# Last stage of an audio tower block: semaphore waits, interleaved merges, and the order of routing and gating

## What was changed

- TensorE: waits that a later or earlier wait already implies are left out (`loaded`, `r_copied.before`, `w_copied.before`, `yT0_copied`, `he_ready` and others).
- Merge c is done in halves: its first six products, then six of d alternating with the last six of c, then the last six of d; ScalarE copies by halves.
- transpose_y and route come before the gate's last parts; the routing products go to banks 6 and 5 behind column T.
- ScalarE: copies of y's transpose and squash move ahead; exp_routes stands beside exp_gate.
- VectorE: routing logits and ranks before the gate's logits, state before the gate's weights, then delta_out and remainder ahead of the second weighing; expert 0 is added sooner.

```diff
         u12_ready, u12_copied = signal("u12_ready"), signal("u12_copied")
-        p1b_ready, p1b_copied = signal("p1b_ready"), signal("p1b_copied")
-        u12b_ready, u12b_copied = signal("u12b_ready"), signal("u12b_copied")
+        p1b_ready, p1b_copied = signal("p1b_ready", 2), signal("p1b_copied", 2)
+        u12b_ready, u12b_copied = signal("u12b_ready", 2), signal("u12b_copied", 2)
         vb_ready = signal("vb_ready")
...
                         pe.wait_ge(*pa_loaded[s].now(n // 2))
-                        pe.wait_ge(*r_copied.before(n))
                         pe.wait_ge(*d_ready.before(n))
...
                 def merge_a(n):
-                    pe.wait_ge(loaded, 1)
                     pe.wait_ge(*kk_copied.now(n))
...
                 def merge_b(n, s):
-                    pe.wait_ge(loaded, 1)
                     pe.wait_ge(*p1_copied.now(n))
...
 
-                def merge_c(n):
-                    pe.wait_ge(loaded, 1)
+                def inner_c(m):
+                    return pe.matmul(bank[m // 6][DH:P, (m % 6) * DH:(m % 6 + 1) * DH],
+                                     ATM[0:DH, m, P + DH:2 * P], TL[0:DH, m, :], start=True, stop=True, skip_group_check=True)
+
+                def inner_d(m, s):
+                    return pe.matmul(bank[m // 6][0:DH, (m % 6) * DH:(m % 6 + 1) * DH],
+                                     P1B[DH:P, m, :], UF[s][DH:P, m, DH:P], start=True, stop=True, skip_group_check=True)
+
+                def merge_c_first(n):
                     pe.wait_ge(*u12_copied.now(n))
-                    for m in range(NM):
-                        mm = pe.matmul(bank[m // 6][DH:P, (m % 6) * DH:(m % 6 + 1) * DH],
-                                       ATM[0:DH, m, P + DH:2 * P], TL[0:DH, m, :], start=True, stop=True, skip_group_check=True)
+                    for m in range(NM // 2):
+                        mm = inner_c(m)
                     mm.then_inc(p1b_ready.sem, 1)
 
-                def merge_d(n, s):
-                    pe.wait_ge(loaded, 1)
+                def merge_cd(n, s):
+                    pe.wait_ge(*p1b_copied.now(n, 1))
+                    for m in range(NM // 2):
+                        md = inner_d(m, s)
+                        mc = inner_c(m + NM // 2)
+                    md.then_inc(u12b_ready.sem, 1)
+                    mc.then_inc(p1b_ready.sem, 1)
+
+                def merge_d_last(n, s):
                     pe.wait_ge(*p1b_copied.now(n))
-                    for m in range(NM):
-                        mm = pe.matmul(bank[m // 6][0:DH, (m % 6) * DH:(m % 6 + 1) * DH],
-                                       P1B[DH:P, m, :], UF[s][DH:P, m, DH:P], start=True, stop=True, skip_group_check=True)
+                    for m in range(NM // 2, NM):
+                        mm = inner_d(m, s)
                     mm.then_inc(u12b_ready.sem, 1)
...
                     if b == 0:
-                        if n > 1:
-                            pe.wait_ge(*yT0_copied.now(n - 2))
                         pe.wait_ge(*vb_ready.now(n))
                         pe.wait_ge(*u12b_copied.now(n))
-                        pe.wait_ge(*w_copied.before(n))
                     else:
-                        pe.wait_ge(*s_copied.now(n, b))
                         pe.wait_ge(*r_copied.now(n, b))
...
                 def transpose_stats(it):
-                    pe.wait_ge(*mean_ready.now(it))
+                    if it:
+                        pe.wait_ge(*h2_ready.before(it))
+                    else:
+                        pe.wait_ge(*mean_ready.now(it))
                     pe.wait_ge(*std_ready.now(it))
-                    pe.wait_ge(*h2_ready.before(it))
                     for b in range(BLK):
...
                     if m == 0:
-                        pe.wait_ge(*pb_loaded[s].now(it // 2))
-                        pe.wait_ge(*h2_ready.before(it))
+                        pe.wait_ge(*mean_ready.now(it))
                     elif m == 1:
...
                 def project_out(it):
-                    pe.wait_ge(*onT0_copied.now(it))
                     pe.wait_ge(*onT1_copied.now(it))
...
                     pe.wait_ge(*y_ready.now(e))
-                    pe.wait_ge(*w_copied.now(min(e + 1, NB - 1)))
-                    pe.wait_ge(*he_ready.before(e))
                     for a in range(HALF):
...
                 def route(e, s):
-                    pe.wait_ge(*yT0_copied.now(e))
                     pe.wait_ge(*yT1_copied.now(e))
                     for a in range(HALF):
                         for b in range(BLK):
-                            mm = pe.matmul(bank[5][b * SC:(b + 1) * SC, 0:P], router[:, a, :], YT[s][:, a, b * P:(b + 1) * P],
+                            mm = pe.matmul(bank[6][b * SC:(b + 1) * SC, T:T + P], router[:, a, :], YT[s][:, a, b * P:(b + 1) * P],
                                            start=(a == 0), stop=(a == HALF - 1), skip_group_check=True)
                     mm.then_inc(z_ready.sem, 1)
 
                 def match_anchors(e):
-                    pe.wait_ge(loaded, 1)
                     pe.wait_ge(*q_ready.now(e))
-                    pe.matmul(bank[5][:, P:P + BLK * NE], qT[:, :], anchors[:, :, :].rearrange("p b e -> p (b e)"),
+                    pe.matmul(bank[5][:, T:T + BLK * NE], qT[:, :], anchors[:, :, :].rearrange("p b e -> p (b e)"),
                               start=True, stop=True, skip_group_check=True).then_inc(match_ready.sem, 1)
 
                 def hidden(e, s, k):
                     if k:
                         pe.wait_ge(*he_ready.now(e, k))
-                    else:
-                        pe.wait_ge(*he_ready.before(e))
                     for a in range(HALF):
                         mm = pe.matmul(bank[6][:, 0:T], w1e[:, a, k, :], YT[s][:, a, :], start=(a == 0), stop=(a == HALF - 1))
                     mm.then_inc(hid_ready.sem, 1)
 
                 def expert_out(e, k, b):
-                    pe.wait_ge(*he_ready.now(e, k + 1))
-                    pe.wait_ge(*(acc_done.now(e, BLK * (k - 1) + max(b + 1, 2)) if k else acc_done.now(e - 1, BLK * (NE - 1) + max(b + 1, 2))))
+                    if b == 0 and k == NE - 1:
+                        pe.wait_ge(*he_ready.now(e, k + 1))
+                    if b == 0:
+                        pe.wait_ge(*(acc_done.now(e, BLK * (k - 1) + 2) if k else acc_done.now(e - 1, BLK * (NE - 1) + 2)))
+                    elif b == 2:
+                        pe.wait_ge(*(acc_done.now(e, BLK * k) if k else acc_done.now(e - 1, BLK * NE)))
                     pe.matmul(expert_bank(b), HE[k % 2][:, b * P:(b + 1) * P], w2e[:, k, :], start=True, stop=True)\
...
                         expert_out(f, 5, 0)
-                    if 0 <= n < NB:
-                        merge_c(n)
+                    if 0 <= e < NB:
+                        transpose_y(e)
+                    if 0 <= n < NB:
+                        merge_c_first(n)
                     if 0 <= it < NB:
                         gate_x(it, it % 2, 3)
+                    if 0 <= n < NB:
+                        merge_cd(n, n % 2)
+                    if 0 <= e < NB:
+                        route(e, e % 2)
+                    if 0 <= it < NB:
                         gate_s(it, 1)
                     if 0 <= f < NB:
                         expert_out(f, 5, 1)
                     if 0 <= n < NB:
-                        merge_d(n, n % 2)
-                    if 0 <= e < NB:
-                        transpose_y(e)
+                        merge_d_last(n, n % 2)
                     if 0 <= it < NB:
                         gate_out(it)
+                    if 0 <= e < NB:
+                        match_anchors(e)
                     if 0 <= n < NB:
                         updates(n, n % 2, 0)
                     if 0 <= it < NB:
                         fold_gate(it)
                     if 0 <= e < NB:
-                        route(e, e % 2)
+                        hidden(e, e % 2, 0)
                     if 0 <= n < NB:
                         state_update(n, n % 2, 0)
-                    if 0 <= e < NB:
-                        hidden(e, e % 2, 0)
-                        match_anchors(e)
-                    if 0 <= n < NB:
                         outputs(n, 0)
                     if 0 <= f < NB:
                         expert_out(f, 5, 2)
                     if 0 <= n < NB:
                         kb_state(n, n % 2, 1)
                     if 0 <= e < NB:
+                        hidden(e, e % 2, 1)
                         expert_out(e, 0, 0)
                         expert_out(e, 0, 1)
-                        hidden(e, e % 2, 1)
                     if 0 <= n < NB:
...
 
-                def copy_merge_c(n):
-                    act.wait_ge(*p1b_ready.now(n))
-                    copy(P1B[DH:P, 0:6, :], blocks(0, slice(DH, P), DH))
-                    copy(P1B[DH:P, 6:NM, :], blocks(1, slice(DH, P), DH)).then_inc(p1b_copied.sem, 1)
-
```

(109 more changed lines are left out.)

## The program it belongs to

```python
# delta rule, per head, chunks of 32: A = tril(kb k^T, -1); T = inv(I + A); state S
u, w = T @ v, T @ kb
o = q @ S + tril(q @ k^T) @ (u - w @ S);  S = S + k^T @ (u - w @ S)
# gate over four branches
logits = gelu(concat(x, branch_stats) @ mlp_w1 + b1) @ mlp_w2 + b2
w = softmax(logits / temp)                     # per head, 4 branches
o = w0 * fir_short + w1 * fir_long + w2 * delta_out + w3 * v
h = h + rmsnorm(o) @ Wo
# experts, on y = layernorm(h)
q = tanh((y @ router) / 0.3); logits = -(6 - q @ anchors) * 0.5 / temp
top two of six -> softmax -> expert_weights
h = h + sum_e expert_weights[e] * gelu(y @ w1[e]) @ w2[e]
```

## The kernel as it stood

| | us |
|---|---|
| median of 3 | 2450.05 (2447.44 to 2452.71) |
| the profiled execution's own time | 2473.14 |
| span of the profile | 2471.4 |
| busy: TensorE, weight load | 2295.2, 1661.9 |
| busy: VectorE, ScalarE, GpSimd | 1856.7, 1364.0, 555.5 |

### One profiled run, no edit

The page is one execution under the profiler, slowest core; times in us unless marked ns, Lnnn a source line. Parts: engine busy times, 40 slices in busy tenths (PEclk is TensorE's granted clock), DMA queues, the critical chain, the costliest instruction groups (busy, mean ns, idle before and its releaser), DMA issues.

```text
span 2471.4 us, 54259 instructions
## 1 busy us (share of the span) xinstructions
PE 2295.2 (93%) x20796; PEld 1661.9 (67%) x20796; DVE 1856.7 (75%) x5111; ACT 1364.0 (55%) x2694; POOL 555.5 (22%) x413
## 2 busy tenths in 40 slices
PE   6999999999799789999999999999999999999997
PEld 4666666666588566766666666666666667666665
DVE  5999999999597357766777767776776567666765
ACT  4888888888434245445544554455445554455453
POOL 1444444444300011111111111111111111111111
PEclk9999999999768589999999999999999999999999
DMA  3777776777778512322233223222232223222300
GB/s 95 234 243 240 237 242 223 245 237 237 270 271 328 200 62 67 124 75 68 68 127 103 69 68 109 88 75 68 90 107 100 68 73 124 75 68 68 125 21 19
DMA packets 224300, 334.49 MB, mean 135 GB/s; under 512 B 113870, under 2 KB 190766, under 8 KB 215342
## 3 DMA queue, kind: packets, MB, share of 16 engines
q1 hardware_dynamic: 219726, 309.01, 38.1%
q10 hardware_dynamic: 2304, 12.58, 1.2%
q0 software_dynamic: 2016, 9.44, 1.0%
HBM read 191.66 MB, written 164.23 MB: 144 GB/s over the span
## 4 chain that ended last, share of the span: by engine, by line
PE 47%; DVE 9%; ACT 8%; issue 3%; POOL 0%; DVEq 0%
PE bank L1669 8%; PE bank L1663 7%; PE bank L1589 6%; PE bank L1476 4%; PE bank L1627 4%; PE bank L1550 3%; PE bank L1566 2%; PE bank L1509 2%; PE bank L1517 2%; DVE c L2069 2%; ACT L1851 2%; ACT L1802 2%; ACT L1797 2%; PE bank L1596 1%; PE bank L1487 1%
## 5 line engine op out<-in xcount | busy, mean ns | idle before, releaser
L2104 DVE SCALAR_TENSOR_TENSOR v_all<-bank,we,v_all 128x256 f32<-128x256 f32 x576 | 265.1, 476 | 181.3 <-PE bank L1669 176.1
L1669 PE MATMUL bank<-w2e,HE 128*128 128x256 f32 x1152 | 332.4, 397 | 31.7 <-DVE v_all L2104 27.0
L739 DVE SCALAR_TENSOR_TENSOR Y<-bank,convw,Y 128x383 f32<-128x383 f32 (+2 forms) x576 | 330.5, 602 | 3.1 <-ACT Y L627 2.7
L1663 PE MATMUL bank<-v_all,w1e 128*128 128x384 f32 x768 | 285.6, 494 | 0.5 <-ACT HE L1802 0.5
L445 PE MATMUL bank<-pb,wqkv 128*128 128x384 f32 x768 | 282.1, 491 | 1.8 <-DVE Y L739 1.8
L1669 PEld LDWEIGHTS bank<-w2e,HE 128*128 128x128 f32 x1152 | 191.9, 190 | 88.9 <-ACT HE L1802 34.6
L1802 ACT ACTIVATE HE<-bank 128x384 f32<-128x384 f32 x192 | 94.1, 490 | 223.7 <-PE bank L1663 222.6
L1589 PE MATMUL bank<-v_all,w1g 128*128 128x384 f32 x512 | 193.6, 501 | 2.0
L1663 PEld LDWEIGHTS bank<-v_all,w1e 128*128 128x128 f32 x768 | 136.3, 190 | 75.1 <-issue 19.6
L1780 ACT ACTIVATE first_stage<-bank 32x384 f32<-32x384 f32 (+1 forms) x192 | 88.7, 478 | 165.2 <-PE bank L1576 126.3
L445 PEld LDWEIGHTS bank<-pb,wqkv 128*128 128x128 f32 x768 | 132.0, 191 | 60.9 <-DVE Y L739 8.1
(11 more groups left out here) (217 smaller groups left out, 5248.6 us busy)
## 6 DMA issues: line engine op xcount, KB each, us to landing
packa<-pa SPq DMA_DIRECT2D x32, 1932.0 KB, 6.2
v_all<-packa SPq DMA_DIRECT2D x32, 1932.0 KB, 8.2
packb<-pb SPq DMA_DIRECT2D x32, 768.0 KB, 6.5
v_all<-packb SPq DMA_DIRECT2D x32, 768.0 KB, 10.3
toeplitz<-taps SPq DMA_DIRECT2D x128, 190.0 KB, 5.4
toep<-toeplitz SPq DMA_DIRECT2D x32, 760.0 KB, 7.5
packb<-fsk SPq DMA_DIRECT2D x32, 384.0 KB, 3.1
first_stage<-fl SPq DMA_DIRECT2D x32, 384.0 KB, 8.7
```

The costliest lines, as they stand in the source:

```text
L739: dve.scalar_tensor_tensor(out=Y[:, j, lag:T], in0=proj_bank[j][:, 0:T - lag], scalar=convw[:, j, CK - 1 - lag:CK - lag], in1=Y[:, j, lag: ...
L1663: mm = pe.matmul(bank[6][:, 0:T], w1e[:, a, k, :], YT[s][:, a, :], start=(a == 0), stop=(a == HALF - 1))
L1669: pe.matmul(expert_bank(b), HE[k % 2][:, b * P:(b + 1) * P], w2e[:, k, :], start=True, stop=True)\
L2104: dve.scalar_tensor_tensor(out=HA[s][:, b, :], in0=expert_bank(b), scalar=we[s][:, b, k:k + 1], in1=HA[s][:, b, :], op0=ALU.mult, op1=ALU. ...
```

## Measured

The edit saved 2.8% of the run time.

The changed kernel takes 2384.95 us (median of 4, 2374.67 to 2394.91) where the kernel before takes 2451.38 us: a ratio of 0.9718, 95% interval 0.9679 to 0.9756, that is 66 us less, with 60 to 79 us inside the interval.

A forecast was written before the change was run, and what follows sets the result against it. The prediction took TensorE to bound the steady last stage; 1.6 us of shorter waits plus 0.5 us from alternating merges gave 2.1 us a step, times 31 steps 65 us, hence 2385 us, range 2366 to 2410.

The forecast's parts named there:

- all shorter waits: TensorE's three waits on VectorE's results, some 1.9 us in a step, forecast to shrink by 1.6 us.
- TensorE sets the step, and it waits for VectorE only: Steady last stage: TensorE busy 48.03 of about 50 us; VectorE's order stands behind all three waits, 1.97 us idle.
- The waits shrink by 1.6 us: Expert matmul, first kb_state and first q_state wait some 1.9 us a step, all on the path; 1.6 us gained.
- About 0.3 us of waits left, next to the second product with the state: Counting VectorE's new order through with the old durations leaves about 0.3 us a step, next to q_state.
- The routing falls into VectorE's idle time: Ranking and logits start ahead of the gate's end, falling into VectorE's 3.85 us idle before the gate's fold.
- A quarter to a half of 1.54 us from alternating opposite corners: Merges c and d, 1.54 us each: interleaving halves on opposite corners should overlap 0.4 to 0.8 us, taken as 0.5.
- Waits that are already satisfied are worth nothing: TensorE's waits left out by the change were satisfied already, so the forecast gave them nothing.
- The sum of 2.1 us times 31: 1.6 us from waits plus 0.5 from merges a step, times 31 steps: 65 us, giving 2385 us.
- a new wait of 0.7 us: Possible new wait in the step under the changed order; the forecast then gave 2405 us.
- The other side, ScalarE's order making TensorE wait over 2.1 us a step: Squash, four short copies and two gelus ahead of gate_out and updates: 2460 us; chance of slower by over 0.2% 0.05.
- this relieves a follower only: ScalarE runs both exponentials under one table load; the forecast held that this relieves only a follower.

## Review

### Why the prediction was right, and where its steps were off

The forecast was 2385 us, in a range of 2366 to 2410 us; measured were 2384.95 us, against 2451.38 us before. The main cause is VectorE's new order in the second half of the step, together with ScalarE's two exponentials side by side: with these two orders alone put back, the changed kernel's step grows from 47.53 to 48.93 us and its time to 2416.1 us. That is 1.40 of the 2.48 us that a step became shorter (50.01 us before). What ScalarE's side of it is worth alone is open. The parts in a step:

| part | forecast, us | shown, us | by |
|---|---|---|---|
| VectorE's order (forecast: all shorter waits) | 1.6 | 1.40 | old order put back |
| alternating products | 0.5 | 0.51 | alternation taken out |
| covered waits | 0 | 0.06 | put back, and left out alone |
| everything else | no term | 0.51 | remainder only |

- **TensorE sets the step, and it waits for VectorE only.** Right. Its idle time fell from 1.97 to 0.81 us in a step. The waits of an expert product and of the first product with the new state are gone, 0.82 and 0.69 us each.
- **The waits shrink by 1.6 us, and that is what the step gains by them.** The forecast took the idle time of TensorE for the price of its waits. The idle time shrank by 1.16 us only, but each wait costs more than it shows. The first product with the new state waited 0.48 us with the old order put back, and the stretch from the start of the products before it to the start of the next piece behind it took 1.68 us; without the wait it took 0.93 us, 0.75 us less. Around the expert product, the same stretch took 2.26 us with 0.72 us of idle time in it and 1.33 us without. So 0.53 of the 1.40 us are busy time of TensorE (47.26 against 46.73 us in a step). A forecast that counts idle time alone left this out, and it was made up for by counting too few waits as left; that the term came out near is in part luck.
- **About 0.3 us of waits left, next to the second product with the state.** Mis-sized. 0.43 us are left there, on delta_out, and 0.31 us ahead of the last updates, on the second remainder. The forecast counted the routing weights at their old lengths. The last of them grew from 0.18 to 1.07 us beside a GpSimd multiply, and it stands ahead of delta_out. Likewise the forecast took the old comparison's 1.56 us as its own length; it was a collision, its twin takes 0.26 us. With GpSimd's multiplies cut to 64 columns the wait on delta_out goes and the step falls to 46.84 us. The other wait, on the second remainder, stays there, so it is not GpSimd's doing: the remainder comes behind two additions of the mixture, 2.01 us together, of which the old list had one further ahead.
- **The routing falls into VectorE's idle time.** Right, but this is not all of the order's gain. With those multiplies cut the order is worth 0.78 us (47.62 against 46.84 us, one run each), with them 1.40 us. The other 0.62 us are GpSimd's multiplies costing less in the new order, 0.69 instead of 1.31 us.
- **A quarter to a half of 1.54 us from alternating opposite corners, taken as 0.5.** Right: 24 instructions went from 1.36 us, six products of each kind in a row, to 0.85 us, and the step from 48.05 to 47.53 us.
- **Waits that are already satisfied are worth nothing.** Right within 0.06 us a step: all of them put back give 47.59 us, and left out of the kernel before give 49.95 instead of 50.01 us.
- **The sum of 2.1 us times 31.** The miss of this sum is a term that the forecast left out. With VectorE's old order back, the step is still 1.08 us under that of the kernel before, of which alternation and covered waits explain 0.57. The other 0.51 us are what is left of the change: TensorE's list, the halved copies, and ScalarE's earlier copies and tanh. About 0.3 us of them are shorter waits (1.61 against 1.9 us in a step, above all the first product with the state, 0.48 against 0.69). For that one the traces offer a reason: in the kernel before, ScalarE's tanh of the routing (1577.09 us) stands ahead of the gate's exponential, and VectorE waits 2.00 us for the latter; with the tanh earlier it waits 0.89 us. This was read, not tried by a run of its own, and how the 0.51 us divide among the parts is open. (With a new wait of 0.7 us the same sum gives 2407 us, not 2405.)
- **Why the total still fits.** From the first to the last product with Wo the profile after has 75.3 us less: 28 steps are 2.48 us shorter, the first one 1.96 and the last two 2.3 and 1.6 us. What follows the last one takes 2.6 us more (34.8 against 32.2 us), so this part of the stage gives some 73 us. The filling of the pipeline ahead of it took 7.8 us less (80.8 against 88.6 us), but at a mean granted clock of 0.72 against 0.62, so it is not put down to the change. The two profiled executions differ by 79 us, and the medians by 66 us, with an interval of 60 to 79 us. The four times after are 2374.67, 2376.09, 2393.8 and 2394.91 us: their median falls where no run lies. That the forecast hits it to 0.1 us is luck; the stage itself was underestimated by about 8 us.
- **The other side, ScalarE's order making TensorE wait over 2.1 us a step.** It did not come: from 950 to 2330 us the profile after lists no wait of TensorE on ScalarE. ScalarE ran two table loads of 1.28 us less in a step (62 instructions less in all), and its busy time fell from 24.91 to 22.54 us. The forecast held that this relieves a follower only; no run tried it apart from VectorE's order.

Two statements of the Trainium skill bear on this. The Trainium skill's page "TensorEngine Tiling (Array Packing)", Key Properties, says that different tiles can load weights and multiply in parallel; the trace agrees, with 35 ns an instruction when two opposite corners alternate and 64 ns on one corner in the kernel before. The Trainium skill's page "SBUF — State Buffer", Who interferes with whom, says that a VectorE instruction with two inputs in SBUF contends with a GpSimd instruction that reads SBUF, and its Summary: rules for kernel authors says that the second one to issue is blocked until the first has finished. The trace agrees: with the old order put back, the comparison of 1.56 us begins 0.09 us behind a GpSimd multiply of 1.52 us and ends 0.13 us behind it.

### What to carry to other kernels

Where a follower's results hold the bounding engine up, look for the follower's long idle time in the same step, and move into it whatever does not depend on what it waits for. Before adding up durations for a new order, compare each operation with its twin: one that took six times as long as its neighbour of the same shape stood in a collision here, and in the new order another operation did. Do not price a wait of TensorE at its idle time alone: 0.48 us of it cost 0.75 us here. Small products on one corner of TensorE's array were worth alternating with independent ones on another (0.51 us of a step of 48); waits that are already satisfied were not worth hunting (0.06 us).

### What was not expected of the hardware

- A small operation of VectorE with two operands in SBUF was held up by a GpSimd multiply of 128x768 as a larger one was: 18 columns took 1.07 instead of 0.18 us, 108 columns 1.56 instead of 0.26 us. By the kernels with GpSimd's two multiplies cut to 64 columns, these cost the changed kernel 0.69 us in a step of 48 and the old order 1.31 us; the new order is worth 0.78 us without them.
- A wait of TensorE costs more than the idle time that the profile shows ahead of the instruction: four instructions that began right behind others took 0.61 us, the same four behind a wait 0.71 us, and the next piece started 0.55 instead of 0.45 us after their start. The piece ahead of them takes 0.65 us and without a wait they start 0.48 us into it; behind a wait these 0.17 us of overlap are lost as well. So 0.48 us of idle time cost 0.75 us.
- Even the short GpSimd multiply of 64 columns took 1.06 us as one of VectorE's large multiplies ran beside it (it started at 1516.66, the latter from 1516.62 for 0.96 us); the next of the same size took 0.29 us (old order, GpSimd's multiplies cut):

```profile
1516.62 0.96 DVE L2018 TENSOR_TENSOR DL<-DL,WT 128x768 f32<-128x768 f32 x1
1516.66 1.06 POOL L2273 TENSOR_TENSOR v_all<-v_all,WT 128x64 f32<-128x64 f32 x1 [11.41 <-DVE WT L2012]
...
1517.87 0.29 POOL L2280 TENSOR_TENSOR v_all<-v_all,WT 128x64 f32<-128x64 f32 x1
```
